# The half rows of two attention groups issued by ACT instead of SP

## The chip, the cores and the metric

The kernel runs on one core of one Trainium2 chip. Its engines work side by side, each through its own list of instructions: PE (TensorE, matrix products), DVE (VectorE), ACT (ScalarE), POOL (GpSimd) and SP (SyncE, which here only issues transfers). They wait for each other by semaphores. A transfer (DMA) is issued by an engine into that engine's own queue and moved by 16 DMA engines that all queues have in common; when it has landed it counts up a semaphore by 16. The metric is the device time of one execution in microseconds (us), lower is better. The time before is 972.6 us, the median of 3 runs (971.92 to 974.66).

## The reference

The network has two layers on 2 sequences of 1024 tokens with 128 features: a windowed attention with a memory, a mixture of experts, a second attention, and a channel mix, each followed by a layer norm and a residual sum. The change lies in the second attention. It has 16 heads of 8 features, without a mask:

```
query = heads(ct_q @ Wu_q + b) + heads(rope(ct_q @ Wq_r + b))      # ct_q = x @ Wd_q + b
key   = heads(ct_kv @ Wu_k + b) + heads(rope(x @ Wk_r + b))
value = heads(ct_kv @ Wu_v + b)
attn  = softmax(query @ key.T / scale)                             # 1024 x 1024 for each of 2 x 16 heads
out   = (attn @ value) @ Wo + b
x = x + layernorm(out)
```

All is float32 in the reference.

## The kernel before, in words

**Groups.** `second_attention` (from line 1338) works on 8 groups of 4 heads: groups 0 to 3 are the heads of the first sequence (b = 0), groups 4 to 7 those of the second. A group has two units u of 512 queries each.

**Three bf16 parts.** Queries and keys are split into three bf16 numbers whose sum is the float32 number, and the products of the parts are put into the rows of one long contraction. There are 8 features x 9 products of parts. The first 72 rows of that contraction are in the tiles QS (queries) and KS (keys), 3 x 24 rows; they serve for both halves of the keys. For the row maxima a second matmul works beside the first on rows 72 to 127 of the array, for the other half of the keys, and has its own copy of the operands there: QH and KH, the half rows, 24 + 24 + 16 rows.

**Preparation block** (lines 1398 to 1543). It goes over the tokens in four steps j of 512, two for each sequence. PE makes query and key, DVE adds the rotation, ACT and POOL split the sums into the three parts in the tile SPL, and SP stores these to the DRAM tensors parts_q and parts_k (line 1532, 6 transfers in a step). Between the second and the third step SP waits until the parts of the first sequence have landed, and then loads from them: `stack(sp, 0)` brings QS and KS of group 0 (lines 1369 and 1370, 6 transfers of 192 KB), `stack_halves(sp, 0)` QH and KH of group 0 (lines 1379 and 1380, 6 transfers). The stores of the third and fourth step follow, then `stack(sp, 1)` and `stack_halves(sp, 1)`, and at the end SP waits until all parts have landed (lines 1542 and 1543). All engines meet at the end of the block.

**Load patterns.** The source of a QS or QH transfer has the copies as its outermost dimension (3, in the last half rows 2); that of KS or KH has the parts there (again 3 or 2):

```
q_i = parts_q[i, DH1 * g:DH1 * (g + 1), :, :, :].unsqueeze(0).to_broadcast([m, DH1, 2, 4, NB])
```

**Attention block** (from line 1587). PE makes 16 row scores for a unit (lines 1659 and 1660, one matmul on QS and KS, one on QH and KH), DVE takes each row's maximum over 1024 keys (line 1777). POOL splits the 16 maxima of a unit in parts, PE turns them (1668), ACT copies them (1733), and POOL puts them as three more rows into QS by a transfer of 12 KB on its own queue (line 1622). Only then PE can make the scores with keys in rows (1678), ACT the exponentials (1740), and PE the sums of the values (1689). Row scores run 24 ahead of that. The first row score of group 0 or 1 waits for all its 12 transfers (lines 1656 and 1657). SP issues the tiles of group 2 at the start of this block, and those of later groups as buffers come free.

Of the kernel before, what the change touches and what calls it, by code (L numbers as in the profile page):

```python
# [67 lines left out]
def build(nc, packA, packB, packC, x_in, mem, out):  # L68
# [4 lines left out]
    with ctx:  # L73
# [48 lines left out]
        XNT = sb("XNT", [P, TOK])  # L122
        experts(nc, sem, w, ident, ps, XNT, Y, n0, n1, y_statistics(1), loaded_b, WE, WC, packC, loaded_c)
        second_attention(nc, sem, w, ident, idb, ps, XNT, Y, ATT, n1, n2, loaded_c)
        channel_mix(nc, sem, w, ident, ps, XNT, Y, n2, norm, y_statistics(3), out)

# [807 lines left out]
def wait(eng, sem, value):  # L934

    if isinstance(value, int) and value <= 0:
        return
    eng.wait_ge(sem, value)
# [399 lines left out]
def second_attention(nc, sem, w, ident, idb, ps, XNT, Y, ATT, n1, n2, loaded_c):  # L1338
# [10 lines left out]
    with ExitStack() as c0:  # L1349
# [10 lines left out]
        rows_set, parts_out = sem("sa_rows_set"), (sem("sa_parts_out0"), sem("sa_parts_out1"))  # L1360
# [3 lines left out]
        def stack(sp, g):  # L1364

            for i in range(3):
                rows = slice(3 * DH1 * i, 3 * DH1 * (i + 1))
                q_i = parts_q[i, DH1 * g:DH1 * (g + 1), :, :, :].unsqueeze(0).to_broadcast([3, DH1, 2, 4, NB])
                sp.dma_start(QS[rows, g % NQ, :, :, :].rearrange("r u h n -> r (u h n)"), q_i).then_inc(stacked[g % NQ], 16)
                sp.dma_start(KS[rows, g % NQ, :, :, :].rearrange("r u h n -> r (u h n)"),  # L1370
                             parts_k[:, DH1 * g:DH1 * (g + 1), :, :, :]).then_inc(stacked[g % NQ], 16)

        def stack_halves(sp, g):

            for i in range(3):
                m = 3 if i < 2 else 2
                rows = slice(NP8 + 3 * DH1 * i, NP8 + DH1 * (3 * i + m))
                q_i = parts_q[i, DH1 * g:DH1 * (g + 1), :, :, :].unsqueeze(0).to_broadcast([m, DH1, 2, 4, NB])
                sp.dma_start(QH[rows, g % 2, :, :, :].rearrange("r u h n -> r (u h n)"), q_i).then_inc(halved[g % 2], 16)
                sp.dma_start(KH[rows, g % 2, :, :].rearrange("r h n -> r (h n)"), parts_k[0:m, DH1 * g:DH1 * (g + 1), 1, :, :]  # L1380
                             ).then_inc(halved[g % 2], 16)

        with ExitStack() as c:
# [14 lines left out]
            with nc.Block() as block:  # L1398
                @block.gpsimd
                def _(pool):  # L1400
                    n1.gpsimd(pool)
                    pool.memset(VA[:, :, :, :, DH1:DH1 + 1], 1.0).then_inc(rows_set, 1)
                    for n in range(NQ):
                        pool.wait_ge(rows_set, 1 + n)
                        pool.memset(KS[64:96, n, :, :, :].bitcast(F32), TWO_ONES).then_inc(rows_set, 1)
                    pool.wait_ge(rows_set, 1 + NQ)

                    def third_part(u):
                        pool.wait_ge(second_part, u + 1)
                        pool.tensor_tensor(SPL[:, (u // 2) % 2, u % 2, 2, :], rest[:, u % 2, :], SPL[:, (u // 2) % 2, u % 2, 1, :],  # L1410
                                           ALU.subtract).then_inc(split, 1)

                    for u in range(2 * NJ):
                        pool.wait_ge(first_part, u + 1)
                        wait(pool, split, u - 1)
                        pool.tensor_tensor(rest[:, u % 2, :], qk[:, u % 2, :], SPL[:, (u // 2) % 2, u % 2, 0, :],
                                           ALU.subtract).then_inc(rest_ready, 1)
                        if u:
                            third_part(u - 1)
                    third_part(2 * NJ - 1)  # L1420
                    pool.wait_ge(split, 2 * NJ)
# [36 lines left out]
                @block.scalar  # L1458
                def _(act):
                    def compressed(j):  # L1460
                        act.wait_ge(ct_psum, j + 1)
                        wait(act, v_psum, j - 1)
                        act.activation(CT[:, j % 2, :], ps[:, 0, :], ACT.Identity, bias=w("b_down")).then_inc(ct_ready, 1)

                    for j in (2, 3):
                        n1.deviation_y(act, j)
                    for j in (0, 1):
                        n1.xnt_of(act, j, XNT)
                    compressed(0)
                    compressed(1)  # L1470
                    for j in (2, 3):
                        n1.deviation_x(act, j)
                    for j in range(NJ):
                        if 0 < j < NJ - 1:
                            n1.xnt_of(act, j + 1, XNT)
                            compressed(j + 1)
                        for k in range(2):
                            u = 2 * j + k
                            act.wait_ge(qk_ready, u + 1)
                            wait(act, parts_out[j % 2], 16 * 6 * (j // 2))  # L1480
                            act.activation(SPL[:, j % 2, k, 0, :], qk[:, u % 2, :], ACT.Copy).then_inc(first_part, 1)
                            act.wait_ge(rest_ready, u + 1)
                            act.activation(SPL[:, j % 2, k, 1, :], rest[:, u % 2, :], ACT.Copy).then_inc(second_part, 1)
                        act.wait_ge(v_psum, j + 1)
                        act.wait_ge(rows_set, 1)
                        b, kc = j // 2, 4 * (j % 2)
                        for n in range(4):
                            ins = act.activation(VA[:, 4 * b:4 * b + 4, kc + n, :, 0:DH1],
                                                 ps[:, 7, P * n:P * (n + 1)].rearrange("p (g h d) -> p g h d", h=4, d=DH1), ACT.Copy)
                            ins.then_inc(v_read, 1)  # L1490
                    act.wait_ge(v_read, 4 * NJ)

                @block.vector
                def _(dve):
# [30 lines left out]
                @block.sync  # L1525
                def _(sp):
                    for j in range(NJ):
                        b = j // 2
                        for k, parts in enumerate((parts_q, parts_k)):
                            sp.wait_ge(split, 2 * j + k + 1)  # L1530
                            for i in range(3):
                                sp.dma_start(parts[i, D // 4 * b:D // 4 * (b + 1), j % 2, :, :],
                                             SPL[:, j % 2, k, i, :]).then_inc(parts_out[j % 2], 16)
                        if j == 1:
                            sp.wait_ge(parts_out[0], 16 * 6)
                            sp.wait_ge(parts_out[1], 16 * 6)
                            sp.wait_ge(rows_set, 1 + NQ)
                            stack(sp, 0)
                            stack_halves(sp, 0)
                    stack(sp, 1)  # L1540
                    stack_halves(sp, 1)
                    sp.wait_ge(parts_out[0], 16 * 12)
                    sp.wait_ge(parts_out[1], 16 * 12)

# [528 lines left out]
```

## Time and profile before

| | us |
|---|---|
| median of 3 runs | 972.6 |
| profiled execution | 972.75 |
| its span, from the first to the last instruction | 971.0 |
| PE busy | 765.1 (79%) |
| DVE busy | 589.7 (61%) |
| ACT busy | 517.0 (53%) |
| POOL busy | 179.4 (18%) |
| row maxima, line 1777 (256 of them) | 301.0 |
| exponentials, line 1740 (512 of them) | 270.2 |

The span contains layers with different limits, so the shares of the whole span tell little about one stage. The preparation block's main work runs from about 455 to 512 us, the attention block from 542 to about 912. Between the two PE, DVE, ACT and POOL have a stretch without work. In the 40 slices of the page this is where the busy digits of all engines are 0 or 1 while DMA shows 2 to 4 tenths.

### The profile page before, as it was taken

The page shows a single profiled execution, that of the slowest core. Times are in us where ns is not written, and L with a number is a line of the kernel's source. Part 1 is how long each engine was busy: PE and PEld are TensorE (multiplying, and loading weights), DVE is VectorE, ACT ScalarE, POOL GpSimd, SP SyncE. Part 2 cuts the span into 40 slices and gives each one's busy share as a digit, 9 for nine tenths or more (in the row PEclk, how much of TensorE's full clock was granted, in tenths as well). Part 3 has the DMA queues.
Part 4 walks back from the last instruction along what each step waited for, and adds up shares of the span by engine and source line. Part 5 has one row for each costly group of instructions (what it writes and reads, how often), then busy time and mean ns, then how long its engine had stood idle before and what let it go on. Part 6 is the DMA issues. An engine that isn't in the chain of part 4 may idle for free. (4 is left out here: it accounts for less than half of the span.)

```text
span 971.0 us, 15910 instructions
## 1 busy us (share of the span) xinstructions
PE 765.1 (79%) x5742; PEld 365.2 (38%) x5759; DVE 589.7 (61%) x1198; ACT 517.0 (53%) x1137; POOL 179.4 (18%) x269
## 2 busy tenths in 40 slices
PE   2899999989554999934670379999999999999744
PEld 1455665634222877722330012322323232332422
DVE  4465665633552333625550678988889898993286
ACT  1544443425441445531230038888888888889664
POOL 3012122110137205045240100110000011100010
PEclk9999999999765999975885559999999999999957
DMA  9100000000243122110013110010111101000001
GB/s 315 41 1 1 1 1 2 1 1 0 81 140 115 48 93 64 34 42 18 22 57 129 76 59 35 10 75 28 57 46 40 67 26 76 3 2 2 1 1 43
DMA packets 32028, 44.99 MB, mean 46 GB/s; under 512 B 3488, under 2 KB 26656, under 8 KB 30032
## 3 DMA queue, kind: packets, MB, share of 16 engines
q1 hardware_dynamic: 29248, 37.75, 11.4%
q0 software_dynamic: 2560, 4.41, 1.6%
q10 hardware_dynamic: 144, 1.81, 0.5%
q8 instruction: 48, 0.79, 0.3%
q14 instruction: 28, 0.23, 0.1%
HBM read 31.43 MB, written 12.32 MB: 45 GB/s over the span
## 5 line engine op out<-in xcount | busy, mean ns | idle before, releaser
L1777 DVE TENSOR_REDUCE sa_NM<-ps 128x1 f32<-128x1024 f32 x256 | 301.0, 1217 | 73.5 <-PE ps L1660 71.3
L1740 ACT ACTIVATE sa_PR<-ps 128x512 f32<-128x512 f32 x512 | 270.2, 599 | 52.4 <-PE ps L1678 50.6
L1678 PE MATMUL ps<-sa_QS,sa_KS 75*32 75x512 bf16 x2048 | 159.1, 386 | 11.9 <-DMA sa_QS<-sa_MT 9.5
L1689 PE MATMUL ps<-sa_PR,sa_VG 128*32 128x512 f32 x1024 | 133.5, 597 | 0.3 <-ACT sa_PR L1740 0.2
L1659 PE MATMUL ps<-sa_KS,sa_QS 64*128 64x512 bf16 x256 | 94.4, 408 | 49.7 <-PEq L1398 36.4
L1660 PE MATMUL ps<-sa_KH,sa_QH 64*128 64x512 bf16 x256 | 94.4, 408 | 0.0
L1678 PEld LDWEIGHTS ps<-sa_QS,sa_KS 75*32 75x32 bf16 x2048 | 43.7, 94 | 113.8 <-ACT sa_PR L1740 61.5
L1659 PEld LDWEIGHTS ps<-sa_KS,sa_QS 64*128 64x128 bf16 x256 | 22.1, 94 | 144.9 <-issue 89.6
L1267 DVE TENSOR_TENSOR ex_h<-ex_sg,ps 128x352 f32<-128x352 f32 x46 | 23.9, 518 | 74.0 <-ACT ex_sg L1130 69.5
L302 PE MATMUL ps<-WA,ATT 128*128 128x128 f32 x48 | 14.5, 423 | 58.1 <-ACT ATT L261 30.5
L1611 POOL CAST sa_MP<-sa_NM 128x16 bf16<-128x16 f32 x16 | 3.1, 195 | 239.1 <-DVE sa_NM L1777 239.1
L1180 POOL DMA_INDIRECT ex_GY<-sorted_y,ex_POS x32 | 30.5, 953 | 89.5 <-DMA sorted_y<-ex_ys 80.3
L1130 ACT ACTIVATE ex_sg<-ps 128x352 f32<-128x352 f32 x46 | 21.4, 464 | 40.5 <-PE ps L1046 40.4
L665 ACT ACTIVATE Th<-ps 128x512 f32<-128x512 f32 x17 | 10.2, 597 | 58.4 <-remote 58.4
L1689 PEld LDWEIGHTS ps<-sa_PR,sa_VG 128*32 128x32 f32 x1024 | 31.0, 111 | 25.6 <-issue 4.1
L1062 PE MATMUL ps<-WE,ex_hT 128*128 (+1 forms) x276 | 38.9, 277 | 0.7 <-DVE ex_ys L1272 0.6
L1045 PE MATMUL ps<-WE,ex_xT 128*128 x92 | 36.4, 478 | 0.9 <-ACT ex_xT L1125 0.5
L1046 PE MATMUL ps<-WE,ex_xT 128*128 x92 | 35.3, 466 | 0.0
L1062 PEld LDWEIGHTS ps<-WE,ex_hT 128*128 128x128 f32 (+1 forms) x276 | 34.4, 191 | 1.4 <-issue 1.1
L761 POOL TENSOR_TENSOR errsum<-errsum,err 128x128 f32<-128x128 f32 x17 | 13.1, 769 | 117.9 <-DVE err L737 117.9
L1172 POOL DMA_INDIRECT sorted_x<-ATT,ex_POS x32 | 31.2, 977 | 9.8 <-issue 9.4
L302 PEld LDWEIGHTS ps<-WA,ATT 128*128 128x128 f32 x48 | 8.4, 190 | 63.4 <-issue 36.9
(284 smaller groups left out, 1293.3 us busy)
## 6 DMA issues: line engine op xcount, KB each, us to landing
sa_QS<-parts_q SPq DMA_DIRECT2D x24, 192.0 KB
sa_KS<-parts_k SPq DMA_DIRECT2D x24, 192.0 KB
sa_QH<-parts_q SPq DMA_DIRECT2D x16, 192.0 KB
sorted_x<-ex_zeros SPq DMA_DIRECT2D x2, 1472.0 KB, 14.6
sorted_y<-ex_ys SPq DMA_DIRECT2D x46, 64.0 KB
WE<-pack_b SPq DMA_DIRECT2D x2, 1408.0 KB, 8.3
WC<-pack_c SPq DMA_DIRECT2D x1, 1924.5 KB, 8.8
WA<-pack_a ACTq DMA_DIRECT2D x1, 1766.0 KB, 7.1
```

Source lines behind the costliest of these rows:

```text
L1045: pe.matmul(ps[:, n % 2, 0:I], xT[:, n % 2, :], WE[:, e, 0:I].rearrange("p o i -> p (o i)"), start=True, stop=True)
L1046: pe.matmul(ps[:, 2 + n % 2, 0:I], xT[:, n % 2, :], WE[:, e, I:2 * I].rearrange("p o i -> p (o i)"), start=True, stop=True).then_inc(gu_re ...
L1062: ins = pe.matmul(ps[:, YB, 0:P], hT[0:r, n % 2, m, :], WE[0:r, e, 2 * I + D * m:2 * I + D * (m + 1)].rearrange("p o i -> p (o i)"), start ...
L1172: pool.indirect_dma_start(sorted_x[b], bass.IndirectOffsetOnAxis(POS[:, b, c:c + 1], 0), n0.XN[:, HT * b + c // TOPK, :], None).then_inc(s ...
L1180: pool.indirect_dma_start(GY[:, c, :], None, sorted_y[b], bass.IndirectOffsetOnAxis(POS[:, b, c:c + 1], 0)).then_inc(gathered[c // (PC // ...
L1267: dve.tensor_tensor(h[:, n % 2, 0:I], sg[:, n % 2, :], ps[:, 2 + n % 2, 0:I], ALU.mult).then_inc(h_ready, 1)
L1659: pe.matmul(ps[:, 2 * (t % 2), :], QS[0:NP8, g % NQ, u % 2, h, q], KS[0:NP8, g % NQ, 0, h, :], start=True, stop=True)
L1660: pe.matmul(ps[:, 2 * (t % 2) + 1, :], QH[NP8:P, g % 2, u % 2, h, q], KH[NP8:P, g % 2, h, :], start=True, stop=True).then_inc(s_ready, 1)
L1678: ins = pe.matmul(ps[32 * c:32 * (c + 1), bank(n), :], KS[0:KR, g % NQ, kc // 4, h, k:k + 32], QS[0:KR, g % NQ, u % 2, h, :], start=True, ...
L1689: ins = pe.matmul(ps[32 * h:32 * (h + 1), PV, :], VG[:, (u // 2) % 2, kc, h, :], PR[:, kc % 2, h, :], start=(kc == 0), stop=(kc == KC - 1) ...
L1740: act.activation(PR[:, kc % 2, h, :], ps[:, bank(n), :], ACT.Exp, scale=SCALE).then_inc(ring_used, 1)
L1777: dve.tensor_reduce(NM[:, v % 2, x:x + 1], ps[:, 2 * (t % 2):2 * (t % 2) + 2, :].rearrange("p b n -> p (b n)"), AX.X, ALU.max, negate=True ...
```

## The change

SP's program no longer holds the half rows of groups 0 and 1. ACT issues them at the end of its program in the preparation block, after it has waited for the first sequence's parts. Nothing else is changed; the loads have the same shapes and count up the same semaphores.

```
@@ -1489,6 +1489,10 @@
                             ins.then_inc(v_read, 1)
                     act.wait_ge(v_read, 4 * NJ)
+                    act.wait_ge(parts_out[0], 16 * 6)
+                    act.wait_ge(parts_out[1], 16 * 6)
+                    for g in range(2):
+                        stack_halves(act, g)
@@ -1536,9 +1540,7 @@
                             sp.wait_ge(rows_set, 1 + NQ)
                             stack(sp, 0)
-                            stack_halves(sp, 0)
                     stack(sp, 1)
-                    stack_halves(sp, 1)
                     sp.wait_ge(parts_out[0], 16 * 12)
                     sp.wait_ge(parts_out[1], 16 * 12)
```

SP in the preparation block, the end of the loads of group 0 and the stores of the third and fourth step (line 1532 has become line 1536):

```order
 L1370 DMA sa_KS<-parts_k 24x1x4096
-L1379 DMA sa_QH<-parts_q 24x1x4096
-L1380 DMA sa_KH<-parts_k 24x1x2048
-L1379 DMA sa_QH<-parts_q 24x1x4096
-L1380 DMA sa_KH<-parts_k 24x1x2048
-L1379 DMA sa_QH<-parts_q 16x1x4096
-L1380 DMA sa_KH<-parts_k 16x1x2048
-L1532 DMA parts_q<-sp_SPL 32x4x512 x3
-L1532 DMA parts_k<-sp_SPL 32x4x512 x3
```

The six half-row loads ahead of the stores are gone; the stores follow the stacked tiles of group 0 at once. After them the same happens once more with group 1.

ACT at the end of the same block, its last split and value copies and what follows them:

```order
 L1483 ACTIVATE sp_SPL<-sp_rest 128x512
 L1488 ACTIVATE sa_VA<-ps 128x4x4x8 x4
+L1379 DMA sa_QH<-parts_q 24x1x4096
+L1380 DMA sa_KH<-parts_k 24x1x2048
+L1379 DMA sa_QH<-parts_q 24x1x4096
+L1380 DMA sa_KH<-parts_k 24x1x2048
+L1379 DMA sa_QH<-parts_q 16x1x4096
+L1380 DMA sa_KH<-parts_k 16x1x2048
```

These are the half rows of group 0; six more rows of the same kind follow for group 1, and then the end of the block.

The end of SP's program in the block after the change, with its waits (in brackets), and the first loads of the attention block:

```order
L1369 DMA sa_QS<-parts_q 24x1x4096
L1370 DMA sa_KS<-parts_k 24x1x4096
L1398 UNCONDITIONAL_BRANCH [waits sa_parts_out1,sa_parts_out0]
L1590 UNCONDITIONAL_BRANCH [waits barrier_Pool_Activation_PE_DVE_SP_release]
L1369 DMA sa_QS<-parts_q 24x1x4096
```

The last load before the wait for all parts is now a stacked tile of group 1; before, six half rows stood between that and the wait.

## Rows read from the trace of the kernel before

**Rows 1.** PE's waits, 500 to 600 us: who, for whom, us, times, longest

```profile
PE ps L1659 <- PEq L1398: 36.4, 1, 36.4
...
PE ps L1678 <- DMA sa_QS<-sa_MT: 3.8, 2, 2.7
```

**Rows 2.** Timeline of PE, ACT, POOL around the gap: start, us, engine, line

```profile
505.89 0.39 PE L1455 MATMUL ps<-WC,WA 128*128 128x128 f32 x2
542.65 0.58 PE L1659 MATMUL ps<-sa_KS,sa_QS 64*128 64x512 bf16 x1 [36.38 <-PEq L1398]
...
510.53 0.76 ACT L1488 ACTIVATE sa_VA<-ps 128x128 f32<-128x128 f32 x4
563.01 0.27 ACT L1733 ACTIVATE sa_MT<-ps 48x128 bf16<-48x128 f32 x1 [51.72 <-PE ps L1668]
...
509.92 2.26 POOL L1410 TENSOR_TENSOR sp_SPL<-sp_rest,sp_SPL 128x512 bf16<-128x512 f32 x2
```

**Rows 3.** Timeline of SP's issues in the same stretch

```profile
503.81 0.88 SPq L1369 DMA_DIRECT2D sa_QS<-parts_q  x1
...
508.42 0.68 SPq L1379 DMA_DIRECT2D sa_QH<-parts_q  x1
...
512.63 7.59 SPq L1532 DMA_DIRECT2D parts_q<-sp_SPL  x3
...
531.86 0.88 SPq L1369 DMA_DIRECT2D sa_QS<-parts_q  x1
...
540.11 1.60 SPq L1380 DMA_DIRECT2D sa_KH<-parts_k  x1
```

**Rows 4.** Timeline of SP, 514.12 to 515 us, the last of three stores

```profile
514.14 6.09 SPq L1532 DMA_DIRECT2D parts_q<-sp_SPL  x1
```

**Rows 5.** Windows: stretch, its us, each engine's busy us, granted clock, DMA share, GB/s

```profile
504.00:506.00 2.00, 1.83 (x16) 1.78 (x16) 1.90 (x4) 0.80 (x3) 0.75 (x1) 1.00 0.08 16
516.00:520.00 4.00, 0.00 (x0) 0.00 (x0) 0.00 (x0) 0.00 (x0) 0.00 (x0) 0.50 0.19 80
534.00:536.00 2.00, 0.00 (x0) 0.00 (x0) 0.00 (x0) 0.00 (x0) 0.00 (x0) 0.50 0.18 64
536.00:542.00 6.00, 0.00 (x0) 0.00 (x0) 0.00 (x0) 0.00 (x0) 0.00 (x0) 0.50 0.20 79
544.00:562.00 18.00, 9.56 (x32) 1.68 (x32) 18.00 (x17) 0.00 (x0) 1.50 (x5) 0.50 0.19 77
564.00:572.00 8.00, 3.26 (x14) 0.56 (x16) 6.55 (x6) 0.58 (x1) 0.31 (x1) 0.50 0.19 59
600.00:640.00 40.00, 38.86 (x438) 12.16 (x432) 35.54 (x33) 33.24 (x66) 4.20 (x13) 1.00 0.07 24
```

**Rows 6.** Page, DMA issues: transfer, engine, count, KB each, median us to landing

```profile
sa_QS<-parts_q SPq DMA_DIRECT2D x24, 192.0 KB
...
parts_q<-sp_SPL SPq DMA_DIRECT2D x12, 128.0 KB, 2.5
...
sa_KH<-parts_k SPq DMA_DIRECT2D x16, 96.0 KB
```

**Rows 7.** Line 1532, all 24 stores of the parts

```profile
DMA to landing us min/median/max: 2.0/2.6/11.4
```

**Rows 8.** Line 1622 on POOL's queue: 560 to 570, then 605 to 620 us

```profile
DMA to landing us min/median/max: 8.0/8.0/8.0
...
DMA to landing us min/median/max: 2.2/2.2/2.2
```

**Rows 9.** Kernel start: first issues; queue totals from 2 to 5 and 5 to 7

```profile
0.81 0.60 SPq L397 DMA_DIRECT2D XR<-x_in  x1
...
0.81 0.38 ACTq L488 DMA_DIRECT2D WA<-pack_a  x1
...
q10 hardware_dynamic: 65, 0.92, 82.5%
...
q1 hardware_dynamic: 54, 0.03, 4.3%
```

More of the change, by code:

```diff
@@ L1491, in _ @@
                     act.wait_ge(v_read, 4 * NJ)
+                    act.wait_ge(parts_out[0], 16 * 6)
+                    act.wait_ge(parts_out[1], 16 * 6)
+                    for g in range(2):
+                        stack_halves(act, g)
                 @block.vector
@@ L1538, in _ @@
                             stack(sp, 0)
-                            stack_halves(sp, 0)
                     stack(sp, 1)
-                    stack_halves(sp, 1)
                     sp.wait_ge(parts_out[0], 16 * 12)
```

## The prediction

> **What bounds the kernel now.** I read the waits of PE first, then the timeline around the longest of them, then SP's issues, then the DMA load by stage. Over the stretch from 500 to 600 us one wait of PE stands out: 36.4 us before the first row score, put down to the end of the block rather than to data [rows 1]. PE's last preparation matmul starts at 505.89 and the first row score at 542.65; ACT ends at 510.53 + 0.76 = 511.29, POOL at 512.18 [rows 2]. So from 512 on only SP keeps the block open. Its issue rows show with what: six transfers of group 0's stacked tiles from 503.81 (called S0 below), six half rows of group 0 (H0) from 508.42, twelve stores of the second batch's parts (P) from 512.63, group 1's S1 from 531.86 and H1 up to 540.11 + 1.60 = 541.71; PE starts 0.94 us behind that [rows 2, 3].
>
> Why SP needs 38 us for it: an issue takes 0.68 us when nothing stands in its way (508.42), yet the fifteenth transfer since 503.81 takes 6.09 us, and the twelve stores of P take the 19.2 us from 512.63 to 531.86 [rows 3, 4]. The windows tell the reason. While S0 and H0 run, the DMA share is 0.19 and the rate 80 GB/s [rows 5]: 0.19 is 3 of 16 engines, so 26.7 GB/s each. The code fits: the outermost count of these patterns is 3 (the broadcast, the three parts), in the last half row 2. A 192 KB transfer [rows 6] holds three engines for 0.197 MB / 80 GB/s = 2.46 us, and S0 alone for 14.7 us.
>
> **The change part by part.** It takes 12 issues from SP (of 36 issues between 503.8 and the end of the block 24 stay) and puts them on ACT, behind its last ACTIVATE. What the two waits of ACT ask for (the first batch's parts) has landed long before, since SP issues S0 behind the same waits at 503.81; they cost nothing. At the pace of SP's six from 508.42 to 512.63, 0.70 us each [rows 3], ACT's issues cost 8.4 us, from 511.3 to about 520, and ACT has no work until 563.01 [rows 2]; even with stalls as long as SP's now, that is hidden. If the cover went, each us of ACT past the end of SP would be one us.
>
> SP gets rid of the same 8.4 us of issue, and P is issued at 508.4 instead of 512.6. If issue set the end, PE would start some 8 us earlier. But SP's last wait of the block is for P to have landed. Before, that wait is free: S0 and H0 leave the three engines at 505.6 + 14.7 + 11.1 = 531.4, P's sixteenths on them end by 536, where the windows show S1 take over (64 GB/s, then 79 in long pieces), and SP comes to the wait only at 541.7 [rows 3, 5]. The start at 505.6 is from the window 504 to 506, whose 16 GB/s are a fifth of 80, so 0.4 us of flow [rows 5].
>
> Now the half rows come from a second queue and aim at engines that are already full. The work in front of P's last byte on these engines:
> - S0: 6 x 2.46 = 14.7 us.
> - H0 and H1: each 2 x (2.46 + 1.23) for two QH and KH pairs, and 2.46 + 1.23 for the last pair, which has 16 rows instead of 24, on two engines instead of three, so the same share for each [rows 6]; 11.1 us each, 22.2 together. Before, only H0 stood in front of P.
> - P: 12 x 128 KB over 16 engines is 98 KB per engine; in the window 534 to 536 three engines give 64 GB/s, 21.3 each, so 4.6 us [rows 5, 6].
>
> Whether all of H1 gets in front of P hangs on how an engine serves two queues. Two places show it. At 563.59 POOL puts a 12 KB transfer on its own queue while SP's group 2 is streaming: it lands after 8.0 us, against 2.2 us when the engines are free [rows 8]. So it meets the same engines, and waits 5.8 us, two to three shares of 2.46 us, not for the whole backlog. And at the start of the kernel ACT's load and SP's first load are issued both at 0.81: from 2 to 5 us ACT's queue moves 65 packets and SP's none; from 5 to 7 SP's begins too [rows 9]. Each engine finishes its share of one transfer and then turns to the other queue. With turns of one transfer each, ACT's first half row enters at about 513.5 to 516, when three or four of S0 are done. SP's queue then has 2 or 3 of S0 and the 12 of P, 14 or 15 turns; ACT has 12. All twelve half rows are served before the last of P, short as P's pieces are.
>
> This is also the rule of the Trainium skill, DMA: Bandwidth & Descriptors, section "Queues, rings and completion order": an engine goes round the queue rows it has work for, a packet at a time. Its section "Issuing engines are not separate DMA queues" says that issuing from more engines saves no more than the issuer's time. By the second alone the sum would be 972.75 - 8.4 = 964, near the second rival below; by the first P loses its place and it is the 978.9 below. The 8.0 us above agree with the first.
>
> Sum: 505.6 + 14.7 + 22.2 + 4.6 = 547.1 for P's last byte. From there to PE's first row score I take 1.6 us: the 0.94 that SP's end and PE's start stand apart now, and 0.7 for landing and the wait (bounds 0 and 2.0, the latter the whole shortest time of such a store from issue to landing [rows 7]; I choose near the lower, since the data takes its place within it). PE starts at 548.7 instead of 542.65: +6.1 us.
>
> SP's own issuing is the next candidate. In the rows the fifteenth is let in at 520.2, when S0's sixth ends by my sum (520.3). With half the turns S0 ends near 527, the rest follows as P drains, one per turn of about 2.2 us, and the last of S1 is let in near 545: just under P's landing, so no further cost.
>
> Behind the block nothing gives the 6 us back. Row scores run at DVE's pace (18.00 of 18 us busy in the window 544 to 562, with the clock at 0.50, the 1.2 GHz level), and from 600 to 640 PE and DVE are busy 38.9 and 35.5 of 40 us [rows 5]: a later start is a later end. POOL's first transfer meets group 2's stream as before; PE waits 3.8 us in all for two such [rows 1], which bounds that term at +-4, and I take 0. The profiled execution took 972.75 us (span 971.0, 1.75 around it), 0.15 above the median. 972.75 + 6.1 = 978.9.
>
> **The rivals.**
> *Faster, P keeps its place.* If the halves of ACT get in late (SP's stalled fifteenth transfer holds up ACT's issues too, or ACT gets fewer turns), P has only H0 or less in front of it: 505.6 + 14.7 + 11.1 + 4.6 = 536.0, plus 1.6: PE at 537.6, -5.0 us, 967.7. For it: SP's queue does stall in just that stretch [rows 4]. Against: POOL's transfer got its turns in the middle of a backlog. 12%.
> *Faster, other engines.* If ACT's three shares fall on three idle engines, S0 ends at 520.3, P at 524.9; SP's nine issues behind the fifteenth, which is let in at 520.2 as now, take 9 x 1.6 us at the pace of the slow stretch (19.2 / 12) and end at 534.6: PE at 535.5, -7.1 us, 965.6. For it: the share is 0.19, 13 engines stand idle. Against: POOL's 8.0 us were spent on engines that SP had filled. 5%. The same page, section "Why a DMA increments its semaphore by 16 and not by 1", says that a queue of this kind takes the lowest-numbered engines, whoever issues; no row names engine numbers.
> *No change.* If both queues share one limit of some ten unfinished transfers (14 issued by 514.1, three to four done), P and half rows are let in alternately, P has about seven half rows in front of it and lands near 538, but the last S1 and H1 are let in only when 26 of 36 are done. 36 take 505.6 + 14.7 + 22.2 + 4.6 + 14.7 = 561.8, the last ten about 21: 541, as now; 972. 16%.
> *Slower still.* Two queues may disturb each other: from 564 to 572, beside POOL's transfer, the rate is 59 instead of 77 to 80 GB/s [rows 5]. From 513.5 to 547 at that rate would add 33.6 x (80 / 59 - 1) = 12 us: 991 at worst. 12 KB of POOL can hardly be all of the reason, so I let a third of it into the range; beyond 986 I see 4%.
>
> **How the numbers follow.** The forecast (975.7 to 986) has 63%, no change 16%, the two faster cases 17%, over 986 4%. What can be told from no change is 0.3%, 2.9 us. Slower 0.67, same 0.16, faster 0.17. The likeliest case's own range is 976 to 983. For 8 in 10 the range takes in no change and the near part of the first rival: 968 to 986.
>
> **What would show it.** Right: PE's wait before the first row score grows from 36.4 to about 42 us; SP's last issue of the block ends before the stores land, and the stores of the second batch take some 25 to 35 us from issue to landing instead of at most 11.4 [rows 7]; DMA share stays at 0.19 or little over it apart from P; first row score near 549. Wrong: a share near 0.38 from 514 on (other engines), or P landed by 538 and PE off before 541 (place kept). A first row score at 549 with an unchanged total would mean that the end was set elsewhere.

## The result and the profile after

The changed kernel takes 981.9 us in the median of 15 runs, the kernel before 976.5 in the median of 15 on the same chip. The ratio is 1.0063 with a 95% interval of 1.0045 to 1.0082: 6.1 us slower on the 972.75 of the profiled execution, 4.4 to 8.0 with the interval.

PE's and SP's waits of the changed kernel from 500 to 600 us (who, for whom, us, times, longest; L1661 is the row score, L1545 the wait for all parts):

```profile
PE ps L1661 <- PEq L1398: 43.8, 1, 43.8
PE ps L1661 <- DVE sa_NM L1779: 11.1, 21, 0.9
...
SPq L1545 <- DMA parts_k<-sp_SPL: 3.9, 1, 3.9
```

PE's wait for the end of the block was 36.4 [rows 1]: +7.4. It ends now with SP waiting for stores; before, SP had no such wait. PE's other line of [rows 1], 3.8 us for POOL's transfers, is gone.

SP's and ACT's issues in the changed kernel (start, us, engine, line), the counterpart of [rows 3, 4]; the lone store row is from a window that begins inside the three:

```profile
507.73 0.88 SPq L1369 DMA_DIRECT2D sa_QS<-parts_q  x1
...
512.34 1.86 SPq L1536 DMA_DIRECT2D parts_q<-sp_SPL  x3
...
519.19 9.78 SPq L1536 DMA_DIRECT2D parts_q<-sp_SPL  x1
...
529.01 5.88 SPq L1536 DMA_DIRECT2D parts_k<-sp_SPL  x3
534.93 3.25 SPq L1369 DMA_DIRECT2D sa_QS<-parts_q  x1
...
548.00 1.46 SPq L1370 DMA_DIRECT2D sa_KS<-parts_k  x1
...
515.23 1.30 ACTq L1379 DMA_DIRECT2D sa_QH<-parts_q  x1
...
522.25 1.90 ACTq L1380 DMA_DIRECT2D sa_KH<-parts_k  x1
524.18 3.33 ACTq L1379 DMA_DIRECT2D sa_QH<-parts_q  x1
527.54 1.96 ACTq L1380 DMA_DIRECT2D sa_KH<-parts_k  x1
```

SP issues the stores right behind S0. Again the fifteenth transfer stalls, for 9.78 us instead of 6.09. SP's last issue ends at 549.46; the first row score is at 553.97. ACT stalls too, but is done at 529.50.

What the two queues move from 538 to 545 (packets, MB, share of 16 engines; q10 is ACT's queue, q1 SP's), the landing times of all 24 stores [rows 7], the load by stage [rows 5], and POOL's first transfer [rows 8]:

```profile
q10 hardware_dynamic: 76, 0.42, 15.4%
q1 hardware_dynamic: 98, 0.09, 3.8%
...
DMA to landing us min/median/max: 2.0/2.5/29.3
...
520.00:526.00 6.00, 0.00 (x0) 0.00 (x0) 0.00 (x0) 0.00 (x0) 0.00 (x0) 0.50 0.22 88
538.00:544.00 6.00, 0.00 (x0) 0.00 (x0) 0.00 (x0) 0.00 (x0) 0.00 (x0) 0.50 0.19 72
...
DMA to landing us min/median/max: 5.1/5.1/5.1
```

The stores crawl: SP's queue moves 0.09 MB in 7 us beside 0.42 MB of half rows in ACT's, and the share stays near the 0.19 of three engines. The slowest store lands after 29.3 us instead of 11.4.

The profiled span is 982.2, 11.2 above the one before; 7.4 of it is the gap. The other 3.9 lie ahead of it, as PE's last preparation matmul starts at 509.81 instead of 505.89 [rows 2]:

```profile
509.81 0.39 PE L1455 MATMUL ps<-WC,WA 128*128 128x128 f32 x2
...
553.97 0.58 PE L1661 MATMUL ps<-sa_KS,sa_QS 64*128 64x512 bf16 x1 [43.78 <-PEq L1398]
```

From the first row score to the end it is 982.2 - 553.97 = 428.2 us, before 971.0 - 542.65 = 428.4: in these two executions nothing of the gap is given back. As for what lies ahead, in the changed kernel's execution the clock was 0.66 in the window 42 to 52 us, where it was 1.00 in the profile before. No edit touches that stretch, and several of the kernels below show the same lateness; why some executions have it stays open.

### The profile page after: what moved, and what is told of

Read it like the earlier page. It is cut to its first block and busy times, and to the rows that moved or that the text cites. A ratio compares the mean times of both kernels' runs of the same rounds, so it can differ in the third digit from the quotient of the medians.

```text
span 982.2 us, 15910 instructions
## 1 busy us (share of the span) xinstructions
PE 766.9 (78%) x5742; PEld 365.9 (37%) x5759; DVE 590.8 (60%) x1198; ACT 516.8 (53%) x1137; POOL 179.5 (18%) x269
## 5 line engine op out<-in xcount | busy, mean ns | idle before, releaser
L1661 PE MATMUL ps<-sa_KS,sa_QS 64*128 64x512 bf16 x256 | 94.6, 409 | 57.0 <-PEq L1398 43.8
L1661 PEld LDWEIGHTS ps<-sa_KS,sa_QS 64*128 64x128 bf16 x256 | 22.1, 94 | 152.5 <-issue 96.3
L1735 ACT ACTIVATE sa_MT<-ps 48x128 bf16<-48x128 f32 x16 | 4.1, 258 | 59.1 <-PE ps L1670 59.1
```

What stands on the lines that cost most here:

```text
L1661: pe.matmul(ps[:, 2 * (t % 2), :], QS[0:NP8, g % NQ, u % 2, h, q], KS[0:NP8, g % NQ, 0, h, :], start=True, stop=True)
```

## The experiments

Every kernel ran in 12 or fewer executions beside the kernel before on the same chip. Ratios are against that kernel.

**Half of the change: group 0's half rows alone, or group 1's alone, on ACT** (in short):

```
e1: stack_halves(act, 0); SP: stack(0), stores, stack(1), stack_halves(1)
e2: stack_halves(act, 1); SP: stack(0), stack_halves(0), stores, stack(1)
```

> Only group 0's half rows (H0) go to ACT; group 1's (H1) stay on SP behind its stacked tiles. Theory (the end of the block is set by the landing of the parts P, which share three engines with whatever ACT has queued): P again has only S0 and H0 in front of it and lands near 536, the wait at the end is free, SP's last issue is let in near 541 as in the kernel before: 0, within 2 us of before. Rival A (every half row that ACT issues costs, whichever it is, so half of the change costs half): +3 us. Rival B (the cost lies in ACT's start of the half rows beside S0, which delays group 0's tiles): the full +6 us.

> Only H1 goes to ACT, H0 stays on SP between S0 and P. Theory: P has S0, H0 and by turns all of H1 in front of it, as in the change: SP waits for the parts at the end of the block, first row score near 549, +6 us against before (4 to 8). Rival A (half of the change costs half): +3. Rival B (delay of group 0's tiles): 0, as group 0 is loaded as before until ACT begins.

Measured 0.9974 (0.9951 to 0.9997) and 1.0050 (1.0030 to 1.0070). PE's wait, of the first and of the second kernel:

```profile
PE ps L1661 <- PEq L1398: 34.1, 1, 34.1
```
```profile
PE ps L1661 <- PEq L1398: 42.4, 1, 42.4
...
SPq L1545 <- DMA parts_k<-sp_SPL: 0.6, 1, 0.6
```

All of the loss comes with group 1's half rows, none with group 0's: rivals A and B fall. Group 0's alone even gain a little where 0 was expected, 2.5 us (0.3 to 4.8) in the time and 2.3 in PE's wait. What costs is the six transfers that used to stand behind the stores and now take turns with what SP has in front of them.

One detail differs from what was expected: in the second kernel SP waits only 0.6 us for the stores at the end. They are held up earlier, at their issue (ns min/median/max, first and last start in us):

```profile
L1535 SPq DMA_DIRECT2D parts_q<-sp_SPL x12: 518/758/11106, 474.3 to 542.1; - x12
L1535 SPq DMA_DIRECT2D parts_k<-sp_SPL x12: 518/603/3922, 486.4 to 544.5; - x12
```

One store stalls for 11.1 us, and the last is issued only at 544.5, so SP's last issue of the block is late too. Here group 0's tiles and half rows stand in front of the stores in SP's queue and share the engines with ACT's half rows; that this alone delays the stores is argued, not tested apart.

**The wait for the parts moved.** As the change, but SP waits for the second sequence's parts ahead of group 4 (shortened):

```
-   sp.wait_ge(parts_out[0], 16 * 12); sp.wait_ge(parts_out[1], 16 * 12)   # end of the block
+   if g == NG // 2: the same two waits                                    # in the attention block
+   SPL = a view of WE                                                     # was freed with the block
```

> The changed kernel, but SP waits for the second sequence's parts only where it first needs them, ahead of group 4's tiles in the attention block; the tile SPL is laid into the experts' dead weights so that it lives on. Theory: the 3.9 us that SP waits for the parts at the end of the block go; the next limit is SP's last issue of S1, let in 3.9 us ahead: +2 to +3 us against before, 3 to 4 better than the change. Rival C (the block's end is set by issue alone, SP's or ACT's, and the wait lies beside it): +6, as the change.

Measured 1.0054 (1.0027 to 1.0080). PE's wait:

```profile
PE ps L1662 <- PEq L1398: 39.7, 1, 39.7
```

The wait is gone and PE's is 4.1 us shorter than in the change, as expected. The time doesn't settle it: +2.6 to +7.8 us holds both the expected +2 to +3 and rival C's +6. By the trace alone, the wait is worth 4.1 us in the gap, which speaks against rival C, and SP's late last issue the other 3.3.

**Group 1's half rows behind the block**, all on SP:

```
-   stack_halves(sp, 1)      # end of the preparation block
+   stack_halves(sp, 1)      # attention block, ahead of stack(sp, 2)
```

> The kernel before, but SP issues H1 at the start of the attention block, ahead of group 2's tiles, instead of at the end of the preparation block; nothing on ACT. Theory: SP's last issue of the block is then S1's sixth, 536.5 in the trace of before, P lands at about the same time; first row score near 538: -5 us against before (-3 to -6), if POOL's first 12 KB transfer does not wait longer behind the loads that now stand after the block. Rival D (issue order within three full engines only moves waits about, the total of bytes sets the start): 0.

Measured 0.9952 (0.9922 to 0.9981), -4.7 us; PE's wait:

```profile
PE ps L1659 <- PEq L1398: 31.4, 1, 31.4
```

-5.0 in the gap, -4.7 in the time (-7.6 to -1.8): what the block ends earlier comes off the time, and rival D falls.

**ACT's half rows behind the stores.** The change with ACT's two waits raised to `16 * 12`:

> The changed kernel (old patterns), but ACT issues its twelve half rows only when all parts have landed. Theory: the parts P have only S0 in front of them and land at 505.6 + 14.7 + 4.6 = 525, SP's S1 and ACT's H0 then share the three engines by turns; the block ends near 541 when ACT's last half row is let in, but the first row score then waits for H0 itself, which has S1's transfers between its own: 526 + 2 + 11.1 + 12 = near 551, and PE's wait is put down to a transfer instead of to the block: +6 to +9 us against before. Rival G (only the place of P in the queue matters): the block ends and the row scores start between 530 and 541, -2 to -12.

Measured 1.0086 (1.0061 to 1.0110), +8.4 us.

```profile
PE ps L1661 <- DMA sa_KH<-parts_k: 50.5, 1, 50.5
```

The first row score and ACT's first half row:

```profile
561.93 0.58 PE L1661 MATMUL ps<-sa_KS,sa_QS 64*128 64x512 bf16 x1 [50.53 <-DMA sa_KH<-parts_k]
...
531.08 1.30 ACTq L1379 DMA_DIRECT2D sa_QH<-parts_q  x1
```

The wait is now put down to the half row itself, as expected, and rival G falls: freeing the stores doesn't help where the same engines owe the half rows. The wait grew by 14 us and not by 8 or 9. The stores were not late for that: PE's wait begins at 561.93 - 50.53 = 511.4, 5.1 us later than in the profile before, so ACT's first issue at 531.08 is 526 on that clock, as expected. What the expectation left out is the next group: SP issues group 2's tiles from 548.34 on, and from 555 to 562 SP's queue moves 0.33 MB beside ACT's 0.23. The execution profiled is the slowest of seven (995.8, their median 986.4), so the 14 us need not hold for the others; the +8.4 of the time is within the expected 6 to 9. SP's fifteenth transfer stalls here too.

**Eight engines instead of three.** The feature becomes the outermost dimension of the loads and the copy or part goes inside, so rows come in another order, the same for queries and keys (shortened; `rows` stands for the group's features, and the half rows are changed likewise):

```
-   q_i = parts_q[i, rows].unsqueeze(0).to_broadcast([3, DH1, 2, 4, NB])
+   q_i = parts_q[i, rows].unsqueeze(1).to_broadcast([DH1, 3, 2, 4, NB])
-   parts_k[:, rows]
+   parts_k[:, rows].rearrange("i d u h n -> d i u h n")
```

Without the change, with it, and with group 0's half rows on ACT and all of group 1 issued by SP behind the block:

> The kernel before with the loads' patterns turned: feature outermost (8), copy or part inside it, so the rows of a tile come in another order, the same for queries and keys, and the sums are the same. Theory (the loads are slow since the outermost count 3 leaves 13 of 16 engines idle): the DMA share of these loads rises from 0.19 to about 0.5 and the rate from 80 to over 200 GB/s, a 192 KB transfer holds its engines for 0.9 us, nothing stalls SP, and its 36 issues at 0.68 us set the end: 503.8 + 24.5 = 528.3, first row score near 529: -13 us against before. Rival E (the number of engines has nothing to do with the outermost count; the rate is the memory's or the queue's): share and rate as before, 0.

> The changed kernel with the same turned patterns. Theory: with the engines no longer full, ACT's half rows delay the parts by little, and what the change takes from SP now counts: 24 issues at 0.66 us end near 520, ACT's 12 from 511.3 end near 520 too, first row score near 521: -21 us against before, -8 against the wide kernel without the change. So the same edit that costs 6 us on three engines gains some 8. Rival F (half rows on a second queue cost in any case, by disturbing the first): slower than the wide kernel without the change by some us.

> Turned patterns; ACT issues group 0's half rows alone, SP group 0's tiles and the stores, and all of group 1 is issued by SP at the start of the attention block. Theory: SP's last store is issued near 514, it lands near 517, ACT's six end near 515.5; first row score near 518: -24 us against before. Group 1 is needed 32 row scores, some 36 us, later and is issued within 13 us. If SP's 18 issues behind the block held up something, the first 12 KB transfer of POOL would wait longer for it: then -20 to -22.

Measured 1.0015 (0.9991 to 1.0038), 1.0021 (0.9992 to 1.0050) and 0.9983 (0.9959 to 1.0007): no gain of 13, 21 or 24 us at all. Yet the gap shrank, in the third to 17.1. PE's and SP's waits without the change, then with it:

```profile
PE ps L1659 <- PEq L1398: 23.4, 1, 23.4
```
```profile
PE ps L1661 <- PEq L1398: 22.5, 1, 22.5
...
SPq L1545 <- DMA parts_k<-sp_SPL: 7.5, 1, 7.5
```

The first is the expected -13.0: no store takes over 0.61 us to issue, and rival E, by which share and rate would stay, falls. The second is not the expected -21: the change saves 0.9 us and not 8, since SP then waits 7.5 us for the stores: the slowest lands after 12.4 us instead of 7.9, so the half rows still get in front of them. Eight engines carried 153 GB/s (the window 540 to 548, share 0.51), not 213 as three engines' rate would make it.

The 13 us went in the attention block. From the first row score to the end of the span the wide kernel without the change takes 980.9 - 534.5 = 446.4 us, the kernel before 428.4. (The wide kernel's profiled execution is the slowest of its twelve, so the others may lose less.) The first row score, the PE waits from 600 to 860 us, then PE around one of them, and two windows there (the granted clock is the third number from the right):

```profile
534.50 0.58 PE L1659 MATMUL ps<-sa_KS,sa_QS 64*128 64x512 bf16 x1 [23.38 <-PEq L1398]
...
PE ps L1678 <- DMA sa_QS<-sa_MT: 16.2, 5, 3.5
...
669.15 1.03 PE L1689 MATMUL ps<-sa_PR,sa_VG 128*32 128x512 f32 x8
672.88 0.62 PE L1678 MATMUL ps<-sa_QS,sa_KS 75*32 75x512 bf16 x4 [2.69 <-DMA sa_QS<-sa_MT]
...
664.00:672.00 8.00, 6.17 (x69) 1.73 (x61) 6.39 (x7) 5.72 (x12) 1.13 (x3) 1.00 0.52 155
672.00:680.00 8.00, 7.12 (x52) 1.74 (x56) 3.77 (x4) 3.68 (x7) 0.00 (x0) 0.57 0.26 71
```

POOL's 12 KB transfer falls into SP's burst for a later group; the one issued at 666.3 lands after 6.5 us. In the kernel before, the one issued at 674.8 falls into such a burst too and lands after 5.1; PE waits 5.7 us for five of these over the same stretch, 1.3 at most, and the clock stays at 1.00. Here it waits 16.2, and behind a wait of 2.69 us the clock falls to 0.57 in the next window, most of it at 1.2 GHz.

**Eight engines for groups 0 to 2 only**, the old patterns from group 3 on (`if g < NQ`): without the change, with it, with group 0's half rows on ACT and all of group 1 behind the block, and that without the wait for the parts:

> The kernel before with the turned patterns for groups 0 to 2 only; groups 3 to 7 load with the old ones. Theory (in the kernel that is wide throughout, the 13 us won ahead of the attention are given back from group 3 on, where SP's eight-engine bursts hold up POOL's 12 KB transfer, PE idles about 3 us once a group and the clock then falls to 1.2 GHz for 3 to 7 us): without wide bursts from group 3 on nothing is given back: -13 us against before (-10 to -15), a group takes about 42.7 us again, and no dips of the clock inside the steady attention. Rival H (the loss comes from somewhere else, the new row order or the earlier start): 0 to -4, groups of 46 to 48 us.

> The changed kernel with turned patterns for groups 0 to 2 only. From the traces of the kernels that are wide throughout, PE's wait was 23.4 us without and 22.5 with the change, since SP then waits 7.5 us for the parts: -14 us against before, about -1 against the same kernel without the change, so on wide loads the change costs nothing any more, but gains only 1 of the 8 us of issue. Rival F (half rows on a second queue cost in any case): +3 or more against the same kernel without the change.

> Turned patterns for groups 0 to 2 only; ACT issues group 0's half rows alone, and SP issues all of group 1 at the start of the attention block. Theory: PE's wait is 17 us, as in the kernel with all groups turned, instead of 36.4, and nothing is given back: -19 us against before (-16 to -21). Rival H: -2 to -5.

> As the one before, and SP waits for the second sequence's parts only ahead of group 4 (SPL laid into the experts' dead weights). Theory: the 6.8 us that SP waits for parts at the block's end go; the block ends when ACT's sixth half row and SP's last store are issued (near 516 on the clock of the kernel before), and the first row score then waits for group 0's half rows to land, some 3 us: PE's wait 13 to 14 us, -22 us against before. Rival: the parts' landing hides another wait of the same length: -19.

| kernel | ratio (95%) | median us | PE's wait |
|---|---|---|---|
| without the change | 0.9800 (0.9773 to 0.9827) | 958.0 | 23.3 |
| with the change | 0.9814 (0.9787 to 0.9841) | 959.2 | 21.8 |
| group 1 behind the block | 0.9781 (0.9750 to 0.9811) | 955.2 | 17.7 |
| that, no wait for the parts | 0.9740 (0.9710 to 0.9771) | 953.8 | 15.8 |

The kernel before had a median of 977.7 beside these. The first row score of the first of the four and its waits over 600 to 860 us, and the wait of the last before its first row score:

```profile
529.30 0.58 PE L1663 MATMUL ps<-sa_KS,sa_QS 64*128 64x512 bf16 x1 [23.32 <-PEq L1402]
...
PE ps L1682 <- DMA sa_QS<-sa_MT: 6.1, 5, 1.6
```
```profile
PE ps L1666 <- DMA sa_KH<-parts_k: 15.8, 1, 15.8
```

The loss behind the block is gone: 955.0 - 529.3 = 425.7 us from the first row score to the end. So it came from the wide bursts of the later groups, and rival H falls. -2.0% is more than the expected 13 us: -17 to -22 us of 977.7 by the interval. The 2.7 us between 428.4 and 425.7 are part of the rest, what more there is was not pursued. Between the first two rows the time tells no difference: 1.4 us, give or take about 3.7. So the gain of 8 us that I had expected of the change on wide loads falls. Rival F's loss of 3 or more is not shut out by the time; against it stands PE's wait, which is 1.5 us shorter with the change. All four rows beat both kernels of this case. The last waits for group 0's half rows themselves, for 15.8 us instead of the expected 13 to 14, and its time can't be told from the third's.

## Why the prediction was right

- *SP alone keeps the block open, by full engines.* Right: with the engines less full PE's wait falls from 36.4 to 23.4 us.
- *P loses its place to H1, by turns.* Right, and the step that carries the forecast: the loss is there with H1 on ACT (+0.50%) and absent with H0 (-0.26%). All half rows are served before P's last byte, as forecast: from 552 to 552.7 us ACT's queue moves one last packet, from 552.7 to 554 none, and SP's wait for the stores ends at 549.46 + 3.9 = 553.4. Stores landed after up to 29.3 us, forecast 25 to 35.
- *Turns of one transfer each.* Wrong in the unit. The three engines change queues after every row: from 521.2 to 521.5 us they move three packets of ACT's queue, from 521.5 to 521.8 three of SP's, then three of ACT's again, each an 8 KB row on one engine. From 521 to 529 that makes 48 and 51 packets. [rows 9] was misread: from 5 to 7 us ACT's queue moved 56 packets beside SP's 54, so it had not finished its transfer. The sum doesn't suffer, since a tile or a half row has eight rows on each of its engines, and so has a store (128 rows on 16 engines): counted in rows or in transfers, ACT's twelve are through before SP's fourteen or fifteen. A store's row of 1 KB waits each time for a half row's 4 or 8 KB, and so P crawls. POOL's 5.8 us of [rows 8] can't be read as shares of whole transfers then; what they were stays open.
- *The sum.* Near, with two misses that partly cancel. P's last byte was forecast for 547.1; on the clock of the profile before, 3.9 us earlier, SP's wait for P ends at 549.4, so P took 2.3 us more than its terms (what, was not traced). From there to the first row score it took 0.6 us instead of 1.6. So PE's gap grew by 7.4 us where 6.1 was forecast. The term behind the block, taken as 0 within +-4, is 0 in the traces (428.2 us against 428.4), though not as thought: POOL's first transfer landed after 5.1 us instead of 8.0 [rows 8] and PE no longer waited the 3.8 us of [rows 1], yet the end came no sooner. That the time moved by just the +6.1 of the forecast is luck; its interval of 4.4 to 8.0 holds 7.4 too. The 978.9 stood on an execution of 972.75, where the median of 15 is 976.5.
- *SP's issuing just under P's landing, at no further cost.* Right: forecast near 545, it ended at 549.46, which is 545.5 on the clock of the profile before, and 3.9 us ahead of the stores. But close to the end it is a second limit: without the wait PE's start is only 4.1 us earlier.
- *ACT's issues are hidden.* Right, though they took 14.3 us (515.23 to 529.50) and not 8.4: ACT's tenth to twelfth stall, as SP's do.
- *Rivals.* Other engines: the share is 0.22 and 0.19, not 0.38. P keeps its place: the stores landed at 549.4 on the clock of before, not by 538. No change by one common limit: while SP's fifteenth stood, ACT went on with four issues of at most 0.71 us (519.40 to 522.22), so each queue has its own limit, and the time is clear of no change. Two queues disturbing each other: 72 GB/s from 538 to 544 instead of 79 [rows 5], a small part of what the rival allowed for.

## What to carry to other kernels

Ask of a transfer moved to another queue not only whose issue time it saves, but which transfers it used to stand behind: on shared engines a queue of its own is a way past what stands in the other, and what counts is the last transfer that somebody waits for. When a load's share of the DMA engines is a fixed fraction like 0.19, look at the outermost count of its pattern before its place in the program. And widen only the loads that nobody small competes with: the gain ahead of a block can be lost in it through a few short transfers that come later.

## What the hardware showed unexpectedly

- Two queues on the same engines took turns row by row, about 0.3 us for a row of 8 KB (51 and 48 packets in 8 us), also where one queue's rows had 1 KB: from 538 to 545 us 98 packets with 0.09 MB beside 76 with 0.42.
- Eight engines carried 153 GB/s where three carried 80: 19 GB/s per engine instead of 26.7.
- A wait of PE of 2.69 us behind a late 12 KB transfer was followed by a window with a granted clock of 0.57; in the kernel before, with waits of at most 1.3 us there, it stayed at 1.00.
- Each queue stalled the issue of transfers at a place of its own: SP's at its fifteenth, for 6.09 us before and 9.78 after, ACT's from its tenth on, for 1.90 to 3.33 us.
